# Deformable-convolution loop of a metaformer block: arguments by one matmul, totals of four images together, added matmuls ahead of the loop, another order within a tap

### What does this kernel compute?

```python
def _L0_conv_ref(x, w_dcn, b_dcn, w_off, b_off, gamma, beta):
    om = lax.conv_general_dilated(x, w_off, (1, 1), [(1, 1), (1, 1)], dimension_numbers=('NCHW', 'OIHW', 'NCHW'))
    om = om + b_off[None, :, None, None]
    o1, o2, m = jnp.split(om, 3, axis=1)
    mask = jax.nn.sigmoid(m)
    off = jnp.concatenate([o1, o2], axis=1).reshape(B, K * K, 2, H, W)
    dy, dx = (off[:, :, 0], off[:, :, 1])
    ...
    py = dy + base_y[None]
    px = dx + base_x[None]
    sampled = bilinear_gather(x, py, px)          # zero-padded, 9 taps a pixel
    sampled = sampled * mask[:, None]
    out = jnp.einsum('bckhw,ock->bohw', sampled, wk) + b_dcn[None, :, None, None]
    mu = out.mean(axis=(0, 2, 3), keepdims=True)
    var = out.var(axis=(0, 2, 3), keepdims=True)
    y = (out - mu) * lax.rsqrt(var + BN_EPS) * gamma[None, :, None, None] + beta[None, :, None, None]
    return y * jax.nn.sigmoid(y)

x = x + _L0_conv_ref(_ln_c(x), ...)
t = _to_tokens(x)
t = t + _L0_ffn_ref(_ln_t(t), ...)                # 33 steps, the data choose the op
```

### What was edited?

- **Arguments.** OHI and OLO, the two fp16 parts of the offsets, were two matmuls with 32 rows each into one bank. For images 2 to 7 the parts are now copied by DMA into OMS, one above the other, and one matmul with 64 rows does both. Images 0 and 1 keep the old form.
- **Totals.** AS becomes four tiles (they share memory with tiles of the token mixer), and the four matmuls that add up quarter sums stand together once per four images, each in another 32 columns of the array.
- **Fillers.** 34 matmuls whose result nobody reads (128 x 128 weights, 400 columns, fp16) stand between the layer norm and the first image's taps, 18 of them ahead of the wait for the padded images.
- **Order.** In TensorE's tap the preparation of the next image stands first, where it stood last; in ScalarE's tap the hats stand behind the distances and the pixels.
- **Masks.** On the SyncE queue the store of the second half's masks stood ahead of the masks of image 2 and now stands ahead of those of image 4.

```diff
--- before.py
+++ after.py
@@ -225,6 +225,7 @@
         MSK = sb("MSK", [128, NHALF, HW])
         OHI = sb("OHI", [128, NHALF, HW], FP16)
         OLO = sb("OLO", [128, NHALF, HW], FP16)
+        OMS = sb("OMS", [2 * C, B, HW], FP16)
         far_col = sb("far_col", [128, NHALF])
         far_max = sb("far_max", [1, 1])
         FAR = sb("FAR", [1, 8], I32)
@@ -235,7 +236,6 @@
         ZT = [sb(f"ZT{p}", [PIX, NT, TAPS * O]) for p in range(2)]
         HX = [sb(f"HX{p}", [PIX, HW]) for p in range(XAHEAD)]
         WT = [sb(f"WT{p}", [PIX, 2, 512]) for p in range(3)]
-        AS = sb("AS", [128, HW])
 
 
         U = sb("U", [128, NHALF, HW])
@@ -258,11 +258,11 @@
         W1, W2 = WF[:, 0:FH + 1], WF[:, FH + 1:FH + C + 2]
         B1, B2 = W2[:, C:C + 1], W1[:, FH:FH + 1]
         R = [[sb(f"R{h}{i}", [FH, HW]) for i in range(BQ)] for h in range(NHALF)]
+        AS = R[0]
+        (Qs, Ks), (RB, OS) = ((each[:NHALF], each[NHALF:]) for each in R)
         RT = sb("RT", [FH, 1])
         WR = sb("WR", [128, 4, C])
         WBD = sb("WBD", [128, 4, BQ, C])
-        Qs = [sb(f"Qs{h}", [128, HW]) for h in range(NHALF)]
-        Ks = [sb(f"Ks{h}", [128, HW]) for h in range(NHALF)]
         Vs = [sb(f"Vs{h}", [QC, NQ, 128]) for h in range(NHALF)]
         NM = sb("NM", [QC, NCH, BQ])
         NR = sb("NR", [QC, NQ, BQ])
@@ -270,8 +270,6 @@
         MB = [sb(f"MB{h}", [128, HW], BF16) for h in range(NHALF)]
         PT = [sb(f"PT{h}", [QC, BQ, NQ, HW]) for h in range(NHALF)]
         PTS = sb("PTS", [QC, BQ, HW])
-        RB = [sb(f"RB{h}", [128, HW]) for h in range(NHALF)]
-        OS = [sb(f"OS{h}", [128, HW]) for h in range(NHALF)]
         identb = sb("identb", [128, QC], BF16)
         ones = sb("ones", [128, C])
         onesb = sb("onesb", [128, QC], BF16)
@@ -283,7 +281,7 @@
 
         names = """x_in0 x_in1 ln_const_in w_in conv_const_in step_const_in zeroed
             ln_mean ln_cent ln_sq ln_var ln_sd ln_rs ln_spread ln_norm ln_hi ln_lo w_hi w_lo
-            xi0 xi1 conv_done om_act msk_act om_clamp om_hi om_ready far_part msk_out mask_in0 mask_in1 mask_rep mask_sb
+            xi0 xi1 conv_done om_act msk_act om_clamp om_hi om_ready far_part om_in0 om_in1 msk_out mask_in0 mask_in1 mask_rep mask_sb
             arg_done hat_abs hat_y hat_x hi_y hi_x lo_x lo_yv lo_yp z_done zt_done
             repx_done repy_done hx_done w_done main_done acc_out sum_done u_out
             far_row far_ready
@@ -436,6 +434,13 @@
                 sp.wait_ge(s.msk_act, h + 1)
                 sp.dma_start(mask_dram[h], MSK[:, h, :]).then_inc(s.msk_out, 16)
 
+            def arguments(h, images):
+
+                sp.wait_ge(s.om_ready, h + 1)
+                for i in images:
+                    for part, tile in enumerate((OHI, OLO)):
+                        sp.dma_start(OMS[C * part:C * (part + 1), BQ * h + i, :], tile[C * i:C * (i + 1), h, :]).then_inc((s.om_in0, s.om_in1)[h], 16)
+
             def masks(run, m):
 
                 wait(sp, s.hat_x, run.image(m, NG, -NG))
@@ -453,8 +458,10 @@
             near = Run(NEAR)
             for m in range(1, B):
                 if m == 2:
+                    arguments(0, (2, 3))
+                if m == BQ:
+                    arguments(1, range(BQ))
                     masks_out(1)
-                if m == BQ:
                     sp.wait_ge(s.msk_out, 16 * NHALF)
                 masks(near, m)
 
@@ -567,8 +574,6 @@
             norm_products(X, [(x_in[h], 16) for h in range(NHALF)], s.ln_mean, s.ln_sq, s.ln_var, s.ln_rs, s.ln_spread)
             pe.wait_ge(s.ln_norm, NHALF)
             pe.wait_ge(s.conv_const_in, 16 * 4)
-            pe.wait_ge(s.w_lo, 1)
-            pe.wait_ge(s.zeroed, 1)
 
             def conv(h, t, bank):
 
@@ -581,6 +586,11 @@
                 if t == TAPS - 1:
                     last.then_inc(s.conv_done, 1)
 
+            def fill(count, bank):
+
+                for _ in range(count):
+                    nc.tensor.matmul(bank[:, 0:HW], sel_arg[:, 0:128], sel_y[:, 0:HW], start=True, stop=True)
+
             def mask_rows(g, bank):
 
                 nc.tensor.matmul(bank[:, 0:HW], sel_mask[:, 128 * g:128 * (g + 1)], MSK[0:C, 0, :], start=True, stop=True,
@@ -589,6 +599,11 @@
             def args(run, m, g):
 
                 wait(pe, s.zt_done, run.image(m, NT, g))
+                if m >= 2:
+                    h = m // BQ
+                    pe.wait_ge((s.om_in0, s.om_in1)[h], 16 * (8 if h else 4))
+                    nc.tensor.matmul(pA[:, 0:HW], sel_arg[0:2 * C, 128 * g:128 * (g + 1)], OMS[:, m, :], start=True, stop=True).then_inc(s.arg_done, 1)
+                    return
                 rows = slice(C * (m % BQ), C * (m % BQ + 1))
                 for part in (OHI, OLO):
                     last = nc.tensor.matmul(pA[:, 0:HW], sel_arg[rows, 128 * g:128 * (g + 1)], part[rows, m // BQ, :],
@@ -639,13 +654,12 @@
                                             WT[k % 3][:, bank, at:at + rows * WW], start=False, stop=(k >= run.kind.units - run.kind.per_tap))
                 last.then_inc(s.main_done, 1)
 
-            def total(run, m):
+            def totals(run, m):
 
                 pe.wait_ge(s.acc_out, run.image(m, 1, 1))
-                if m % BQ == 0:
-                    wait(pe, s.u_out, run.image(m) // BQ)
-                i = m % BQ
-                nc.tensor.matmul(pB[O * i:O * (i + 1), 0:HW], tile_sum, AS[:, :], start=True, stop=True).then_inc(s.sum_done, 1)
+                for i in range(BQ):
+                    last = nc.tensor.matmul(pB[O * i:O * (i + 1), 0:HW], tile_sum, AS[i][:, :], start=True, stop=True)
+                last.then_inc(s.sum_done, 1)
 
             def prepare(run, m, t):
 
@@ -660,6 +674,8 @@
                 for m, k in run.order:
                     t, q = divmod(k, kind.per_tap)
                     after, behind = run.beside(m, k, 1), run.beside(m, k, -1)
+                    if q == 0 and m + 1 < B:
+                        prepare(run, m + 1, t)
                     if after and (m or k):
                         spread_y(run, *after)
                     if behind:
@@ -668,29 +684,36 @@
                         ahead = run.tap_beside(m, t, XAHEAD)
                         if ahead:
                             spread_x(run, *ahead)
-                        if m and t == SUM_TAP:
-                            total(run, m - 1)
+                        if m and m % BQ == 0 and t == SUM_TAP:
+                            totals(run, m - 1)
                         if kind.near and m == 0:
                             conv(1, t, pB)
-                        if m + 1 < B:
-                            prepare(run, m + 1, t)
                 products(run, B - 1, kind.units - 1)
-                total(run, B - 1)
+                totals(run, B - 1)
 
             near = Run(NEAR)
+            fill(18, hxp)
+            pe.wait_ge(s.w_lo, 1)
+            pe.wait_ge(s.zeroed, 1)
             pe.wait_ge(xi_ready[0], 16 * 2 * BQ)
             for t in range(TAPS):
                 conv(0, t, acc)
+            fill(4, hxp)
             pe.wait_ge(s.msk_act, 1)
             mask_rows(0, HY[:, 3])
+            fill(2, hxp)
             pe.wait_ge(s.om_ready, 1)
             args(near, 0, 0)
             mask_rows(1, HY[:, 2])
+            fill(2, hxp)
             pixels(near, 0, 0)
+            mask_rows(2, pB)
             args(near, 0, 1)
+            fill(3, hxp)
             pixels(near, 0, 1)
-            mask_rows(2, pB)
+            fill(3, hxp)
             args(near, 0, 2)
+            fill(2, hxp)
             spread_x(near, 0, 0)
             spread_y(near, 0, 0)
             pe.wait_ge(s.mask_sb, NG)
@@ -932,12 +955,12 @@
 
             def prepare(run, m, t):
 
-                if t in HAT_TAPS:
-                    hats(run, m, HAT_TAPS.index(t))
                 if t in ARG_TAPS:
                     distances(run, m, ARG_TAPS.index(t))
                 if t in PIXEL_TAPS:
                     pixels_out(run, m, PIXEL_TAPS.index(t))
+                if t in HAT_TAPS:
+                    hats(run, m, HAT_TAPS.index(t))
                 if t in HIGH_TAPS:
                     y_highs(run, m, HIGH_TAPS.index(t))
 
@@ -950,11 +973,11 @@
 
             def sums_out(run, m):
                 act.wait_ge(s.main_done, run.unit(m + 1, 0))
-                wait(act, s.sum_done, run.image(m))
-                nc.scalar.activation(AS[:, :], acc[:, 0:HW], ACT.Copy).then_inc(s.acc_out, 1)
+                wait(act, s.sum_done, run.image(m) // BQ)
+                nc.scalar.activation(AS[m % BQ][:, :], acc[:, 0:HW], ACT.Copy).then_inc(s.acc_out, 1)
 
             def half_out(run, m):
-                act.wait_ge(s.sum_done, run.image(m, 1, 1))
+                act.wait_ge(s.sum_done, run.image(m, 1, 1) // BQ)
                 nc.scalar.activation(U[:, m // BQ, :], pB[:, 0:HW], ACT.Identity, bias=bn_par[:, 2:3]).then_inc(s.u_out, 1)
 
             def run_taps(run):
```

### What does the profiler show before the change?

One profiled execution on the slowest core, in us unless ns is written; L12 is line 12 of the kernel. 1 busy time (PEld: TensorE's weight loads), 2 busy tenths in 40 slices (PEclk: granted clock), 3 DMA queues, 4 the chain that ended last, 5 costly groups with the idle time before them and its releaser, 6 DMA issues.

```text
span 282.0 us, 4859 instructions
## 1 busy us (share of the span) xinstructions
PE 218.0 (77%) x1616; PEld 96.5 (34%) x1616; DVE 163.9 (58%) x297; ACT 131.4 (47%) x264; POOL 88.1 (31%) x95
## 2 busy tenths in 40 slices
PE   3357899898898999899898981850969698996490
PEld 1112433443444444443534440320325142232130
DVE  3626525677767768576776962650415958346442
ACT  2505533566566666665666422622332044635440
POOL 7400673602998483847659000000000000000000
PEclk9855555999999999999999996555579877999956
DMA  7041000011000101000000000000000000000001
GB/s 241 13 127 56 14 2 0 1 35 72 10 31 12 42 2 42 2 27 17 0 2 0 0 2 8 5 0 16 3 23 0 0 0 0 0 0 0 12 0 58
DMA packets 3953, 6.19 MB, mean 22 GB/s; under 512 B 782, under 2 KB 3120, under 8 KB 3925
## 3 DMA queue, kind: packets, MB, share of 16 engines
q1 hardware_dynamic: 3317, 5.02, 5.5%
q10 hardware_dynamic: 608, 0.82, 0.9%
HBM read 4.03 MB, written 0.82 MB: 17 GB/s over the span
## 4 chain that ended last, share of the span: by engine, by line
PE 56%; ACT 12%; DVE 10%; issue 10%; DMA 5%; DVEq 3%; POOL 1%; SPq 1%; ACTq 1%
PE EX L638 8%; PE EX L614 7%; PE HY L625 7%; PE EX L594 4%; ACT YP L927 4%; PE EX L776 3%; DVE WT L1145 3%; PE HY L847 3%; ACT HX L949 3%; DMA MK<-mask_scratch 2%; PE EX L579 2%; PE HY L552 2%; PE HY L789 2%; PE EX L604 2%; PE EX L648 2%
## 5 line engine op out<-in xcount | busy, mean ns | idle before, releaser
L1145 DVE TENSOR_TENSOR WT<-HY,HX 110x520 f32<-110x520 f32 (+2 forms) x144 | 83.4, 624 | 41.6 <-PE HY L625 35.3
L638 PE MATMUL EX<-WT,ZT 110*32 110x260 f32 (+3 forms) x576 | 46.7, 370 | 0.4 <-DVE WT L1145 0.4
L395 POOL TENSOR_TENSOR XQ<-CH,MK 64x400 f16<-64x400 f32 x23 | 26.0, 1131 | 58.3 <-ACT CH L922 45.1
L949 ACT ACTIVATE HX<-EX 110x400 f32<-110x400 f32 x72 | 35.7, 496 | 16.6 <-PE EX L614 16.6
L625 PE MATMUL HY<-YP,const_f 128*110 128x260 f16 (+3 forms) x288 | 42.1, 272 | 0.0
L625 PEld LDWEIGHTS HY<-YP,const_f 128*110 128x110 f16 x288 | 34.3, 135 | 10.5 <-issue 7.3
L614 PE MATMUL EX<-XQ,const_f 128*110 128x400 f16 x72 | 28.1, 390 | 10.1 <-ACT HX L949 9.2
L397 POOL TENSOR_TENSOR CH<-CH,MK 64x400 f32<-64x400 f32 x23 | 24.2, 1051 | 1.8
L614 PEld LDWEIGHTS EX<-XQ,const_f 128*110 128x110 f16 x72 | 9.4, 131 | 42.0 <-ACT HX L949 24.0
L399 POOL TENSOR_TENSOR XQ<-CH,XQ 64x400 f16<-64x400 f32 x23 | 22.1, 960 | 1.8
L917 ACT ACTIVATE CH<-EX 128x400 f32<-128x400 f32 x24 | 12.1, 505 | 21.3 <-PE EX L594 21.3
(11 more groups left out here) (175 smaller groups left out, 274.3 us busy)
## 6 DMA issues: line engine op xcount, KB each, us to landing
MK<-mask_scratch SPq DMA_DIRECT2D x7, 281.2 KB
XI<-XPHL SPq DMA_DIRECT2D x12, 60.5 KB, 2.1
const_f<-in_const_f SPq DMA_DIRECT2D x1, 640.5 KB, 5.5
X<-in_x SPq DMA_DIRECT2D x2, 200.0 KB, 3.7
mask_scratch<-MSK SPq DMA_DIRECT2D x2, 200.0 KB, 1.9
out<-H SPq DMA_DIRECT2D x2, 200.0 KB, 1.9
W<-in_w_conv ACTq DMA_DIRECT2D x1, 288.0 KB, 4.4
const_f<-in_const_f ACTq DMA_DIRECT2D x1, 274.0 KB, 3.6
```

The source lines that it names most:

```text
L395: eng.tensor_tensor(XQ[m % 2][rows, g, :], CH[rows, g, :], MK[m % 2][rows, g, :], ALU.mult).then_inc(s.hi_x, 1)
L638: last = nc.tensor.matmul(acc[O * j:O * (j + 1), lo * WW:(lo + rows) * WW], ZT[m % 2][:, j, O * t:O * (t + 1)], WT[k % 3][:, bank, at:at + ...
L949: nc.scalar.activation(HX[t % XAHEAD][:, :], hxp[0:PIX, 0:HW], ACT.Copy).then_inc(s.hx_done, 1)
L1145: last = nc.vector.tensor_tensor(WT[k % 3][:, :, at:at + rows * WW], HY[0:PIX, 2 * pair:2 * pair + 2, at:at + rows * WW], windows(HX[t % X ...
```

### What were the times without the change?

| | |
|---|---|
| median of 3 runs | 288.5 us (283.81, 290.05, 288.5) |
| profiled execution | 283.81 us, span 282.0 us |
| TensorE busy in the span | 218.0 us (77%) |
| VectorE busy | 163.9 us (58%) |
| ScalarE busy | 131.4 us (47%) |
| GpSimd busy | 88.1 us (31%) |
| mean granted TensorE clock | 0.829 |
| share of the chain of waits: PE, ACT, DVE, issue, DMA | 56%, 12%, 10%, 10%, 5% |

### What happened to the run time?

The changed kernel takes 272.74 us (median of 12 runs, 265.87 to 279.34), the kernel before 286.55 us in the same measurement (median of 12 runs, 280.05 to 290.05). The change makes the kernel faster, by about 13.8 us in the medians.

A forecast was written before the change was run, and what follows sets the result against it. TensorE was taken to set the pace from the second image, busy 14.90 of 16.05 us. From 288.5 us, 14 us (2.0 us for about seven images), 2 us for masks and 5 us for clock came off: 267.5 us, range 259 to 279.

The forecast's parts named there:

- two terms for matmuls: TensorE, image loop: shared slot for four totals saves 0.7 us an image; one matmul per argument instead of two gives 0.5 us.
- term for the order: Image loop: TensorE idles 1.1 us an image behind ScalarE's HX copy; arguments first in a tap give 0.8 us back.
- term for the clock: Before the first image: fillers raise the clock, 9 us saved, two chances in three; counted as 5 us.
- Totals, forecast 0.7 us an image: Image loop: an image's total is two records near 0.9 us; four share one slot, saving 0.7 us an image.
- Arguments, forecast 0.5 us an image: Image loop: two matmuls of an argument become one; three arguments an image at about 0.17 us each give 0.5 us.
- the way to a slower kernel: Fillers cost 2 us without lifting the clock; TensorE's wait at tap heads delays VectorE's spread 0.5 us in 49 taps: 307 us.
- Masks, forecast 2 us: Image 2's masks leave without waiting for the second half's sigmoid; their load was 6.64 us on the chain, 2 us back.
- the delay: Head: if the fillers do not raise the clock, 18 at the lower rate delay the convolution by 1 to 2 us.

### Why was the prediction right, and which of its steps were not?

The forecast was 267.5 us, 21 us off the 288.5 us of the first three runs, with a range of 259 to 279 us; 272.74 us lies in it. Its direction and its two terms for matmuls held, its term for the order did not, and its term for the clock is not settled. The hit has some luck in it: the terms that held (0.7 and 0.5 us for each of seven images, 2 us for the masks) give 278.1 us by themselves, still inside the range, and 5 of the measured 13.8 us are assigned to no part of the change.

**The main cause is the matmul work taken off TensorE in the image loop.** With the totals of four images and the stacked arguments alone, in the old order and without fillers, the period of an image fell from 16.05 to 14.62 us and the loop from 108.94 to 101.24 us, 7.7 us of the 8.7 us that the whole change takes off the loop in its own profiled execution (100.24 us). TensorE set the pace there, with 14.90 us of work in a period of 16.05 us and VectorE at 12.5 us or less, so work removed was time removed; TensorE's wait for ScalarE stayed at 1.2 us. In whole time the totals alone gave 276.20 us beside 282.63 us, a ratio of 0.977 (0.9707 to 0.9834). With the arguments too, the median was 279.43 us in four runs from 273.71 to 288.39 us, which shows no more than that the direction is the same.

- **Totals, forecast 0.7 us an image.** Three periods in four fall by 0.93 us (16.05 to 15.12 us), the fourth, with all four totals in it, stays (16.39 to 16.36 us): 2.8 us for four images, 0.7 us each. In the trace of the changed kernel the four totals are 8 records in 0.88 us, and before one total was 2 records in 0.86 us. The Trainium skill, TensorEngine Tiling (Array Packing), section Key Properties, says that different tiles of the array can load weights and multiply in parallel; this trace agrees, with four column tiles in the time of one.
- **Arguments, forecast 0.5 us an image.** 15.12 to 14.62 us: 0.50 us. In the trace of the kernel before, the second matmul of such a pair starts 0.18 us behind the first (63.77 and 63.95 us), and there are three pairs an image. The term counted seven images, but images 0 and 1 keep the old form, and the loop fell by 2.9 us (104.09 to 101.24 us), not 3.5 us.
- **Order, forecast 0.8 us an image, about 5.6 us in all.** This step failed. In an ordinary image the order gives 0.63 us alone and 0.50 us on top of the rest: the wait of 1.2 us for ScalarE's copy of the spread x hats (HX) went, and a wait of 0.7 us for the distances (CH, ScalarE's absolute values of the hat arguments) came at the head of a tap. At the first boundary between images ScalarE has four copies in a row, TensorE stood 1.69 us instead of 0.47 us, the clock fell to its lower level for some 7 us, and image 1 took 18.25 us instead of 15.34 us. Over the loop the order gave nothing on top of the rest (100.24 us with it, 100.05 us without) and 0.9 us put alone into the kernel before (108.02 against 108.94 us), which took 283.08 us beside 283.58 us. The danger was named in the prediction as the way to a slower kernel, at 0.5 us in each of 49 taps; it came at one tap in strength. The Trainium skill, TensorE: Matmul & The Clock Gate, section HAM oscillation — how this bites in real kernels, describes waits for DMA of about 3 to 5 us between bursts of matmuls, after which TensorE works on at the low clock. This trace shows the same order of events, at 0.50 from 59.5 to 64 us, behind a wait of only 1.69 us.
- **Masks, forecast 2 us.** The mechanism held and the size was 1.2 us: image 1 took 16.55 us with the masks stored as before and 15.34 us with the store behind the loads, in two kernels that differ in the fillers too. Only in the first did TensorE stand 1.24 us behind GpSimd's last step on the masked x hats. The load that stood 6.64 us on the chain ran mostly beside other work.
- **Clock, forecast 5 us (9 us with two chances in three, less the delay).** Its mechanism did not show in the profiled execution, and its size is open. The fillers do raise the clock, near 18.1 us, but they last 5.99 us, most of it at the lower rate, and move the convolution's start from 16.81 to 18.39 us, and the clock is lost again inside 24 to 28 us, ahead of the image loop. The first product of image 0 starts at 31.83 us against 31.84 us, and image 0 is 0.4 us longer without them (25.19 against 24.83 us). In whole time the fillers alone gave a ratio of 0.994 (0.9887 to 0.9994); the whole change without them took 276.62 us, a ratio of 0.9637 (0.9527 to 0.9747) where with them it is 0.9464 (0.9338 to 0.9591). So they may be worth anything from nothing to the 5 us of the forecast on top of the rest.

What stays open: where the 5 us between the loop's 8.7 us and the medians' 13.8 us come from. The fillers are the first candidate: the two kernels with them and the totals took 272.74 and 273.50 us, the three with the totals and without them 276.20, 276.62 and 279.43 us. The other is image 0, which was 3.1 us shorter in the profiled execution after (24.83 against 27.91 us), by a clock that came back 3.4 us sooner. With the order alone it was 2.4 us shorter, and with the totals alone, which touch nothing in image 0, also 2.4 us. A single profile per kernel does not tell what of that belongs to the change and what to the execution. The same holds for the tail, 110.8 to 119.6 us with the same matmuls.

### What carries over to other kernels?

When one engine fills 93% of a loop's period, look for matmuls that can share a slot (small outputs in other columns of the array, two halves of a contraction in one): here each gave back about the time that it had taken. Moving a wait to the head of a tap only trades one wait for another: follow the queue of the engine waited for through the one iteration that carries extra work; here a stand of 1.69 us there was followed by some 7 us at the lower clock. Filler matmuls ahead of a start stand in the same queue as the work; count their time at the clock that they begin with, and look whether the clock survives until the stretch it is meant for.

### What was not expected of the hardware?

Before the change TensorE was recorded as busy without a break from 36 to 48.8 us, 12.8 us at the lower level, until the clock rose:

```profile
36.00:48.85 12.85, 12.85 (x68) 5.20 (x67) 4.64 (x7) 4.53 (x11) 6.38 (x7) 0.50 0.00 1
```

The 18 fillers saw it rise 5.6 us after their start (12.47 to 18.1 us). The clock in the token mixer differed from one profiled execution to another: the attention stage with its 294 records took 43.78 us at 0.92 in one kernel and 51.40 us at 0.70 in another. Nor does the mean clock alone order the times: of 13 runs of the kernel before, one took 285.56 us at 0.920 and one 283.60 us at 0.828. Such differences are as large as the parts of the change, so the parts had to be read from the periods of single images, all at a clock of 1.00, rather than from the whole time.

From the kernel with the totals and arguments alone, the attention stage at the higher clock:

```profile
200.10:243.88 43.78, 39.24 (x294) 15.77 (x298) 26.77 (x33) 16.00 (x23) 0.00 (x0) 0.92 0.00 0
```
